# Early-fusion block on one core: the first image's transfers on two queues, its scores in two buffers, its key parts split on VectorE

## What was changed

All of it concerns image 0, but for two due times. The fold transfers are split between the queues of SyncE (odd row parity, ahead of the small loads) and ScalarE, with one semaphore for each of the five parts, and the four additions are done by VectorE behind its setup. `load_x` becomes four events of three transfers; image 0's odd ones are issued by ScalarE, all others by SyncE, and they are due 25 units ahead of the transposes (60 for image 0). Image 0's `copy_x` and `copy_y` are done by VectorE. The patch stage of image 1 is due 18 steps later than before. Image 0's fills alternate between `score_ps` and the first two banks of `logit_ps`. The key of image 0 is kept and split by VectorE (`part1` to `part3`), and the eight key transfers of its first stack are issued by ScalarE (`stack_k`). Cut to its core:

```diff
+def score_bufs(c):
+
+    return 2 if c == 0 else 1
...
+def splitter(c, s):
+
+    return ("part3", c) if (c, s) == (0, 1) else ("split3", c, s)
...
-        t0 = c0 - 30 * STEP
+        front = "DVE" if c == 0 else "ACT"
+        t0 = c0 - (12 if c == 1 else 30) * STEP
...
-            add("SP", 5.0, due - 60, ("load_x", c, i), *prior, lag=3.0)
+            for r in range(4):
+                add("ACT" if c == 0 and r % 2 else "SP", 2.0, due - (60 if c == 0 else 25), ("load_x", c, i, r), *prior, lag=3.0)
...
+            add(front, 0.27, due + 3, ("copy_y", c, i), ("conv", c, i, 2),
...
-                    *([("exp_part", *FILL[m - 1])] if m else []), ("keep_p", c, p, 0, i // 4),
+                    *([("exp_part", *FILL[m - score_bufs(c)])] if m >= score_bufs(c) else []),
+                    *([("scores", *FILL[m - 1])] if m else []), ("keep_p", c, p, 0, i // 4),
...
+                      evac_engine="DVE" if (c, s) == (0, 1) else "ACT")
+            if (c, s) == (0, 1):
+                add("DVE", 1.4, due + 17, ("part1", c), *[("keep_f", c, s, g) for g in range(3)])
+                add("DVE", 1.4, due + 17, ("part2", c), ("part1", c))
+                add("DVE", 1.4, due + 17, ("part3", c), ("part2", c))
+                continue
...
+            if c == q == 0:
+                add("ACT", 4.0, due + 20, ("stack_k", c), ("save", c), lag=3.0)
+            add("SP", 4.0 if c == q == 0 else 7.0, due + 20 + q * QUARTER * STEP, ("stack", c, q), ("save", c),
...
-        score_v = score_ps[:, :].rearrange("p (h n) -> p h n", h=2)
+        score_vs = [score_ps[:, :].rearrange("p (h n) -> p h n", h=2),
+                    logit_ps[:, 0:2 * HALF].rearrange("p (h n) -> p h n", h=2)]
+
+        def scores_of(f):
+
+            return score_vs[FILL_NO[f] % score_bufs(f[0])]
...
+            for s, par, c in [(s, 1, c) for s in range(5) for c in range(CH)]:
+                if c == 0:
+                    sp.wait_ge(zeroed, s + 2)
+                first, ph0, t0 = fold_of(s, par, c)
+                sp.dma_start(fold[first:first + CH * (P - 1) + 1:CH, s, t0:t0 + P // 2, :],
+                             conv_v[:, CH * s + c, ph0::2, :]).then_inc(fold_loaded[s], 16)
...
+                    if c == 0:
+                        sp.wait_ge(part_v, 3)
...
+                        if n == 0 and a == 1:
+                            continue
...
-            pool.wait_ge(fold_loaded, 16 * 31)
-            nc.gpsimd.tensor_tensor(Wf[0:KU], fold[0:KU, 0], fold[0:KU, 1], ALU.add).then_inc(setup_g, 1)
-            for s in range(2, 5):
-                pool.wait_ge(setup_g, s - 1)
-                nc.gpsimd.tensor_tensor(Wf[0:KU], Wf[0:KU], fold[0:KU, s], ALU.add).then_inc(setup_g, 1)
-            pool.wait_ge(setup_g, 4)
...
-                    if FILL_NO[(c, *of)] > 0:
-                        pe.wait_ge(score_free, FILL_NO[(c, *of)])
+                    score_v = scores_of((c, *of))
+                    if FILL_NO[(c, *of)] >= score_bufs(c):
+                        pe.wait_ge(score_free, FILL_NO[(c, *of)] + 1 - score_bufs(c))
...
+            for s, par, c in [(s, 0, c) for s in range(5) for c in range(CH)]:
+                if c == 0:
+                    act.wait_ge(zeroed, s + 2)
...
+                if event == "load_x":
+
+                    i, r = of
+                    s = x_slot(c, i)
+                    act.wait_ge(cleared, 6)
+                    if i > 0 and OTHER.index((c, i)) >= X_SLOTS:
+                        filled(act, ("turn_x", *OTHER[OTHER.index((c, i)) - X_SLOTS], 2))
...
+                elif event == "stack_k":
+                    act.wait_ge(saved, 32 * (c + 1))
+                    act.wait_ge(setup_pe, 2)
+                    for r, s in enumerate(K_PARTS):
+                        nc.scalar.dma_start(stack[DF * r:DF * r + DF, 0, 1, :, :],
+                                            scratch[c % 2, 1, s].rearrange("(h d) t -> d h t", h=HF)[:, 0:HF // 4, :]
+                                            ).then_inc(stacked[0], 16)
...
+            dve.wait_ge(fold_loaded[0], 16 * 6)
+            dve.wait_ge(fold_loaded[1], 16 * 6)
+            nc.vector.tensor_tensor(Wf[0:KU], fold[0:KU, 0], fold[0:KU, 1], ALU.add).then_inc(folded, 1)
+            for s in range(2, 5):
+                dve.wait_ge(fold_loaded[s], 16 * 7 if s == 4 else 16 * 6)
+                dve.wait_ge(folded, s - 1)
+                nc.vector.tensor_tensor(Wf[0:KU], Wf[0:KU], fold[0:KU, s], ALU.add).then_inc(folded, 1)
...
+                elif event == "keep_f":
+                    s, g = of
+                    group = ("fqk", c, s, g)
+                    where = filled(dve, group)
+                    cs = span(g)
+                    for to in (qkf[:, 1, cs], parts[:, 1, 0, cs]):
+                        last = nc.vector.tensor_scalar(to, where[:, 0:cs.stop - cs.start], fqkv[:, 1:2], None, ALU.add)
+                    last.then_inc(free(group), 1)
+                elif event == "part1":
+                    copied(dve, *[("fqk", c, 1, g) for g in range(3)])
+                    nc.vector.tensor_tensor(qkf[:, 1, :], qkf[:, 1, :], parts[:, 1, 0, :], ALU.subtract
+                                            ).then_inc(part_v, 1)
+                elif event == "part2":
+                    dve.wait_ge(part_v, 1)
+                    nc.vector.tensor_copy(parts[:, 1, 1, :], qkf[:, 1, :]).then_inc(part_v, 1)
+                elif event == "part3":
+                    dve.wait_ge(part_v, 2)
+                    nc.vector.tensor_tensor(parts[:, 1, 2, :], qkf[:, 1, :], parts[:, 1, 1, :], ALU.subtract
+                                            ).then_inc(part_v, 1)
...
+                        if c == 0:
+                            dve.wait_ge(rowmax, nth("rowmax", c, p, i, j) - 1)
```

More of the change, by code:

```diff
@@ L405, in make_plan @@
             add("POOL", 2.5, due + 17, ("split3", c, s), ("split2", c, s))
-        add("SP", 0.2, due + 18, ("save", c), *[("split3", c, s) for s in range(2)],
+        add("SP", 0.2, due + 18, ("save", c), *[splitter(c, s) for s in range(2)],
             *([("stack", c - 2, 3)] if c >= 2 else []), lag=6.0)
@@ L422, in make_plan @@
             first = due - 2 * STEP
-            add("PE", 0.65, first, ("logits", c, t), ("stack", c, t // QUARTER),
+            add("PE", 0.65, first, ("logits", c, t), ("stack", c, t // QUARTER), *([("stack_k", 0)] if n == 0 else []),
                 *([("strike", *tile(1))] if n else []))
@@ L625, in build @@
         setup_v = sem("setup_v")
-        setup_g = sem("setup_g")
+        folded = sem("folded")
         setup_pe = sem("setup_pe")
@@ L733, in _ @@
             load(rawT[:, 3, :], wo_w)
-            x_flat = x.rearrange("b h w c -> b (h w c)")
             win_v = W_in.rearrange("c (p h s d) -> p s c h d", p=NP, h=2, s=3)
-            def patches(b, row, rows, j0, j1, e0):
-                start = x_flat[b].offset + (row * IMG * CH + j0 * P * CH - CH + e0)
-                return bass.AP(x.tensor, start, [[P * CH, j1 - j0], [IMG * CH, rows], [1, UV - e0]])
             sp.wait_ge(cleared, 6)
@@ L811, in _ @@
         def _(pool):
-            nc.gpsimd.memset(stage[:, 0:5 * NK * D], 0.0).then_inc(zeroed, 1)
             nc.gpsimd.memset(Wf[:, 0, :], 0.0).then_inc(zeroed, 1)
-            pool.wait_ge(zeroed, 2)
+            for s in range(5):
+                nc.gpsimd.memset(fold[:, s], 0.0).then_inc(zeroed, 1)
             nc.gpsimd.memset(ident[:, :], 0.0).then_inc(cleared, 1)
@@ L1005, in _ @@
             pe.wait_ge(setup_done, 4)
-            pe.wait_ge(setup_g, 4)
+            pe.wait_ge(folded, 4)
             pe.wait_ge(cleared, 11)
@@ L1217, in _ @@
             nc.scalar.preload_act_table_set("natural_log_exp_and_others")
-            act.wait_ge(zeroed, 2)
-            for s, (du, dv) in enumerate(SHIFTS):
-                for par in range(2):
-                    ph0 = (par - du) % 2
-                    t0 = (ph0 + du) // 2
-                    for c in range(CH):
-                        first = par * UV + dv * CH + c
-                        nc.scalar.dma_start(fold[first:first + CH * (P - 1) + 1:CH, s, t0:t0 + P // 2, :],
-                                     conv_v[:, CH * s + c, ph0::2, :]).then_inc(fold_loaded, 16)
@@ L1279, in _ @@
                     if c > 0 and p == 0 and s < 2 and g == 0:
-                        act.wait_ge(split_done, nth("split3", c - 1, s))
+                        if (c - 1, s) == (0, 1):
+                            act.wait_ge(part_v, 3)
+                        else:
+                            act.wait_ge(split_done, nth("split3", c - 1, s))
                     if s < 2:
```

71 lines of the change are left out of this document (52 added, 19 removed).

## The program it belongs to

```python
xs = jnp.concatenate([x, *_shift4(x)], axis=-1)                # image and four shifted copies
y = conv(xs, conv_w, window_strides=(16, 16)) + conv_b         # 32 x 32 patches, 128 channels
h = layer_norm(y) * gamma + beta @ dense_w + dense_b           # patch tokens
h = concatenate([h, txt], axis=1)                              # 1101 tokens
# attention, 8 heads of 64, causal mask
q, k, v = split(layer_norm(h) @ W_in + b_in)
h = h + x + softmax(mask(q k^T / 8)) v @ W_out + b_out         # x: the normalised input
# sparse attention, 8 heads of 16, each query keeps its 16 largest logits
x = layer_norm(h); x = x + depthwise_conv3(x) + pos_b
q, k, v = split(x @ qkv_w.T + qkv_b)
_, idx = lax.top_k(q k^T, 16)
h = h + softmax(selected) v_selected @ wo_w.T + wo_b
```

## The kernel as it stood

| | us |
|---|---|
| median of 3 runs (4127.76 to 4135.05) | 4133.57 |
| the profiled execution, its own time | 4142.41 |
| its span | 4140.6 |
| VectorE busy in it | 3575.8 (86%) |
| TensorE busy | 3434.1 (83%) |
| ScalarE busy | 2268.4 (55%) |
| GpSimd busy | 1829.9 (44%) |

### One profiled run, no edit

The page is one execution under the profiler, slowest core; times in us unless marked ns, Lnnn a source line. Parts: engine busy times, 40 slices in busy tenths (PEclk is TensorE's granted clock), DMA queues, the critical chain, the costliest instruction groups (busy, mean ns, idle before and its releaser), DMA issues.

```text
span 4140.6 us, 92874 instructions
## 1 busy us (share of the span) xinstructions
PE 3434.1 (83%) x34936; PEld 2239.0 (54%) x34936; DVE 3575.8 (86%) x5062; ACT 2268.4 (55%) x5793; POOL 1829.9 (44%) x2985
## 2 busy tenths in 40 slices
PE   4877788988988899988998899988988788975555
PEld 4645555555556555555555565555555455543333
DVE  0222599999999999999999999999999999999997
ACT  1655455655665566656665566655665556642222
POOL 2333444454444544454444544454444544442222
PEclk7999999999999999999999999999999999987777
DMA  5200300021100300021100310021000200010000
GB/s 78 52 5 3 88 20 3 3 53 33 25 3 9 79 20 13 8 52 30 20 13 8 79 23 10 4 53 33 15 5 2 60 15 2 2 41 18 13 1 6
DMA packets 233210, 103.54 MB, mean 25 GB/s; under 512 B 195441, under 2 KB 210242, under 8 KB 232770
## 3 DMA queue, kind: packets, MB, share of 16 engines
q1 hardware_dynamic: 228448, 95.64, 10.3%
q10 hardware_dynamic: 4322, 1.97, 0.4%
HBM read 78.86 MB, written 18.67 MB: 24 GB/s over the span
## 4 chain that ended last, share of the span: by engine, by line
DVE 46%; issue 24%; PE 16%; POOL 8%; SPq 3%; ACT 2%; ACTq 0%; DMA 0%; DVEq 0%; POOLq 0%
DVE A L1546 13%; DVE top L1551 10%; DVE M L1560 9%; DVE top L1539 8%; PE bank_ps L988 3%; DVE newmax L1492 3%; POOL PB L912 2%; PE bank_ps L1104 2%; POOL M L946 2%; PE score_ps L1076 2%; PE bank_ps L1167 2%; PE bank_ps L1173 2%; PE logit_ps L1145 1%; ACT PB L1302 1%; DVE negmax L1489 1%
## 5 line engine op out<-in xcount | busy, mean ns | idle before, releaser
L946 POOL TENSOR_SCALAR M<-M,to_mark 128x1101 bf16<-128x1101 bf16 x576 | 731.3, 1270 | 1209.8 <-DVE M L1560 1199.8
L1383 ACT ACTIVATE PT<-bank_ps 128x512 f32<-128x512 f32 x1296 | 755.7, 600 | 676.9 <-PE bank_ps L1173 673.0
L1539 DVE MAX8 top<-logit_ps 128x8 f32<-128x1101 f32 x576 | 749.4, 1301 | 93.9 <-PE logit_ps L1145 93.5
L1551 DVE MAX8 top<-A 128x8 f32<-128x1101 f32 x576 | 749.5, 1301 | 7.3 <-issue 0.2
L1546 DVE MATCH_REPLACE8 A<-top,logit_ps 128x1101 f32<-128x1101 f32 x576 | 746.6, 1296 | 0.9 <-issue 0.9
L1560 DVE MATCH_REPLACE8 M<-top,A 128x1101 bf16<-128x1101 f32 x576 | 744.1, 1292 | 1.2 <-issue 1.2
L1167 PE MATMUL bank_ps<-stack 128*128 128x512 bf16 (+5 forms) x1728 | 571.6, 345 | 131.4 <-POOL M L946 111.6
L1302 ACT ACTIVATE PB<-score_ps,negmax 128x512 f32<-128x512 f32 (+3 forms) x896 | 527.1, 595 | 197.9 <-DVE negmax L1489 131.7
L1321 ACT COPY PTc<-bank_ps 128x512 f32<-128x512 f32 (+2 forms) x800 | 424.7, 546 | 273.8 <-PE bank_ps L988 271.0
L1173 PE MATMUL bank_ps<-turn_m,M 128*128 128x128 bf16 (+1 forms) x5184 | 571.2, 226 | 0.0
L1076 PE MATMUL score_ps<-qk 64*128 64x512 f32 (+4 forms) x1920 | 446.1, 541 | 113.7 <-ACT PB L1302 111.3
(11 more groups left out here) (144 smaller groups left out, 4062.5 us busy)
## 6 DMA issues: line engine op xcount, KB each, us to landing
stack<-qk_parts SPq DMA_DIRECT2D x512, 72.0 KB, 2.7
X<-in_x SPq DMA_DIRECT2D x248, 60.8 KB
X<-in_x SPq DMA_DIRECT2D x248, 57.0 KB
qk_parts<-OT SPq DMA_DIRECT2D x16, 864.0 KB, 5.1
Wp<-in_L_attn_W_in SPq DMA_DIRECT2D x96, 64.0 KB, 2.0
out<-H SPq DMA_DIRECT2D x8, 512.0 KB
X<-in_x SPq DMA_DIRECT2D x248, 3.6 KB
stack<-in_L_tok_conv_w ACTq DMA_DIRECT2D x30, 64.0 KB
```

The costliest lines, as they stand in the source:

```text
L946: nc.gpsimd.tensor_scalar(M[:, n % M_SLOTS, :], M[:, n % M_SLOTS, :], to_mark[:, 0:1], to_mark[:, 1:2], ALU.mult, ALU.add).then_inc(marked, 1)
L1383: nc.scalar.activation(PT[0:rows, q % P_SLOTS, :], where[0:rows, :], ACT.Exp).then_inc(free(group), 1)
L1539: nc.vector.max(top[:, n % M_SLOTS, 0:8], logit_ps[:, 0:L]).then_inc(top8, 1)
L1551: nc.vector.max(top[:, n % M_SLOTS, 8:16], A[:, n % 2, :]).then_inc(top16, 1)
```

## A guess before measuring

VectorE's top-16 search was taken to fill the time from the first logits on, so their start decides. Gains of 30 (to the projection), 36 (attention), 5 (splits to logits) and 8 (after) sum to 79 us: 4055, range 4037 to 4080.

## On the chip

Run time went down by 2.2%.

The changed kernel takes 4042.35 us (median, 4038.75 to 4046.91), the kernel before beside it 4132.14: a ratio of 0.9781, with a 95% interval of 0.9767 to 0.9796. The prediction was 4055 within 4037 to 4080. The profiled execution took 4046.91 with a span of 4045.1, so the spans differ by 95.5 us, where the medians differ by 90 (the profiled execution of the kernel before lies 10 us above its median, this one 4.6). I read the spans.

What follows compares the result with a forecast made beforehand.

Steps and rivals of the forecast that it cites:

- Setup: Start of the kernel up to the first patch transpose: at 38, 6 us earlier, bounds 35 and 41.
- Patch tiles: Image 0's eight patch tiles, issued on two queues: the last ends near 70, against 93 before.
- a tile costs it 5.3 us, and TensorE 3.5 to 4: Image 0's patch tiles: SyncE's issue per tile, with a quarter of image 1's tile (1.8 us), against TensorE's work.
- The rival in which the transfers limit this stage: Before the first projection: second queue gives nothing, 30 us falls to 6, 25 in all, 4109; chance 0.03.
- Attention: Attention of image 0: second score buffer and moved tiles save 36 us, stretch takes 231; bounds 17 and 50.
- The 19.0 us for GpSimd are partly covered: I take half: Attention of image 0: TensorE's waits for GpSimd's scaling, partly hidden behind more score work, 9 us saved.
- 3 us, no more: Attention of image 0: gain from a higher granted clock when TensorE pauses less.
- The rival of the dense stretch: Attention of image 0: nearly all idle time goes, clock stays full; 50 there, total 93, 4041; chance 0.12.
- Splits, save, stacks: Last output matmul to first logits: save at +28, first logits at +53 for +57.8; gain 5, bounds -2 and +10.
- I let them run in turn: Key and query splits: VectorE and GpSimd don't overlap, 10 us together, save at +28 and not +24.
- Behind the first logits: After the first logits: 13 us won on a patch-tile wait, 5 lost; net 8, bounds 0 and 12.
- The slower rival: Images 2 to 7: patch quarters come too late, two stalls of 12.8 us in each, 4210; chance 0.03.

Runs made afterwards that it cites:

- the swap: Against the changed kernel, SyncE's 18 small setup loads issued ahead of its 15 fold transfers: 4035.15 us, 0.9752 of the kernel before.

## Looking back

### Why the prediction held, point by point

**What bounds the kernel.** Right: the gains ahead of the first logits, 83.9 us by their two marks, reach the end whole. They need not: one queue for the patches lost 16 us and more there and got 10 to 13 back.

**Setup.** Right, 39.13 for 38. That the small loads would be last, and not the folds, was read from the earlier trace rows and is shown by the swap. The Trainium skill's rule (DMA: Bandwidth & Descriptors, section "Issuing engines are not separate DMA queues") gave 40 for it; the 39.13 lies between and doesn't decide.

**Patch tiles.** A term that failed: 17 us predicted, 4.2 measured. Its step was "a tile costs it 5.3 us, and TensorE 3.5 to 4", which takes each queue's issue from the earlier trace rows and lets the transfers grow without limit. (By these rates the last tile ends at 71 to 74, not at 70.) For one queue it is true that the issue limits (7.2 us a tile, DMA share 0.37). With two, the DMA share is 0.87 and a tile takes 5.75 us. The earlier trace rows had shown a share of 0.97 at 104 GB/s in the setup, where both queues were at work, and I used it there but not here. It would have given the number: 68 GB/s over the 7.15 us of a tile are 486 KB, with image 1's quarter 608 KB, and at 104 GB/s that is an estimate of 5.8 us a tile. The rival in which the transfers limit this stage was given 0.03 and a gain of nothing; the truth lay between, not half of the way (7.2 to 5.75, where the forecast averaged near 4). The Trainium skill's rule named under Setup holds here in that both queues share the same DMA engines; the issue time that a second issuer saves, which it calls usually small, was worth 37% more GB/s.

**The chain to the projection.** Right, 21.35 us for 21.5.

**Attention.** The direction was right and the size was not: 63.7 us for 36, which is beyond the upper bound of 50. Of its four parts the exponential wait (17.3, of which 0.7 is left) and the two moved tiles (6.9, measured 7.0) came as written. "The 19.0 us for GpSimd are partly covered: I take half" should have been all of it, since the wait hangs on the same buffer, as the run with one buffer shows; with the smaller waits the idle time fell by 41.2, not 26. And "3 us, no more" for the clock measured 17 between the kernels with one buffer and with two. The working had the number in hand: 14% of the time at half clock is 18.7 us of work lost. I took a sixth of it, without a row that said why the clock should stay low when the pauses are gone. In the six kernels whose stretch I read, the clock goes with the pauses: 0.93 in both with one buffer, 0.99 or 1.00 in the four with two. The rival of the dense stretch, given 0.12, is what happened in this stage. Its price of 93 in all then met the short patch term, and the medians fell by 90.

**Splits, save, stacks.** Right: 4.8 us for 5, the save at +29.5 for +28, and the price of GpSimd doing both splits measured as 4.3. The step "I let them run in turn" held too: the two engines' last five operations took 6.3 us (339.58 to 345.89), and each ended as if it had begun when the other engine's was done. The Trainium skill (SBUF — State Buffer, section "SBUF: two separate sides") has a VectorE operation with two SBUF inputs and a GpSimd operation that reads SBUF exclude each other for the whole instruction; the traces agree, with 1.21 and 1.22 us from the end of GpSimd's operation to the end of VectorE's subtraction, and VectorE's cast, with one input, shows the same (0.62 us twice). The forecast led its path through ScalarE's issuing of the key stack, until +39. The wait is there (5.84 us), but with the stack on SyncE it is gone and the first logits are no more than 2 us earlier, so this wait alone does not make the 53 us.

**Behind the first logits.** Right in kind, 11.6 for 8: one wait of 12.76 became one of 4.16. The slower rival, late tiles in images 2 to 7, has nothing for it: one wait behind the first logits, in the whole of the span.

Two errors of opposite sign, -28 us in attention and +13 in patch tiles, leave the forecast 13 us too high. That the time fell within the range is luck: had the patch tiles come as predicted, it would have been near 4030, below the 4037 of the range.

### What to carry to other kernels

Idle times before one engine that name different releasers can be one loop: ask which buffer closes it, and take all of its waits, with the clock that the pauses cost, as the price of that buffer. Before a second queue is given its full share of a stage, read the DMA share with one queue, and the rate that both queues together reached elsewhere in the trace; a stage that is limited by its issue hides the gain of anything ahead of it, and adding the queue uncovers it. A delay ahead of the bounding engine need not be lost one for one: here the part behind it became 10 to 13 us shorter.

### What the runs showed of the hardware

Packets of 202 bytes took 17.5 ns of DMA engine time each when one queue carried them and 30.5 ns when two did (55 to 80 us of the two kernels), so the second queue raised the rate by 37% for an engine share 2.4 times as large. The issuing slows with it: pairs of transfers that took SyncE 0.97 us took 1.2 us and, once, 2.56 us. VectorE and GpSimd took turns over the key and query splits: with float32 operands of 128x1152 in SBUF, whichever began second ended a fixed time behind the end of the other (0.62, 1.21 to 1.22 and 2.23 to 2.25 us by operation, in two kernels). TensorE's granted clock over the attention of image 0 was 0.93 with 43.7 us of pauses in it, in both kernels with one buffer, and 0.99 to 1.00 with 2 to 4 us of them in the four with two buffers whose stretch I read (the changed kernel, the buffer alone, one queue, image 1 due as before).
